# The last two batches of a two-layer transformer block: order of TensorE's work in the tail

## The diff under test

Four constants and the order of the statements in one loop of TensorE's program change, all in the tail. The value products move from the end of their position to the place between its maxima and its exponentials, and come one position later (`PV_LATER` 3 to 4). The position without maxima between batch 14 and batch 15 goes (`TAIL_GAP` 1 to 0), so the maxima of batch 15, and the splitting and transposing of its maxima, come one position earlier against its exponentials. In each of the first six positions of the tail two further products of 512 columns are made whose result nobody reads (`keep_clock`). `TURN_LATER = 1` only names a constant that was there.

```diff
-PV_LATER = 3
-TAIL_GAP = 1
+PV_LATER = 4
+TURN_LATER = 1
+TAIL_CLOCK = 6
+TAIL_GAP = 0
...
-    _here = [...("nm", _z) for _z in TAIL_GROUPS if tail_split(*_z) + 1 == _i and _i > 0]
+    _here = [...("nm", _z) for _z in TAIL_GROUPS if tail_split(*_z) + TURN_LATER == _i and _i >= TURN_LATER]
...
                         max_products(take_pair("max", b, k), k)
-                    if tail_exp(i):
-                        b, k = tail_exp(i)
-                        if k % GP == 0:
-                            wait_for(pe, nm_stacked, b, 32 * NG, 32 * (k // GP + 1))
-                        exp_products(take_pair("exp", b, k), k)
-                    for b, g in TAIL_GROUPS:
-                        if i == tail_split(b, g) + 1 and i > 0:
-                            wait_for(pe, nm_split, b, 2 * NG, 2 * (g + 1))
-                            turn_max_into(take_pair("nm", b, g), g)
                     if tail_pv(i):
                         b, k = tail_pv(i)
                         wait_for(pe, exp_done, b, PAIRS, k + 2)
...
                         pv_products(tail_values(b, k // GP), k, b % 2)
+                    if i < TAIL_CLOCK:
+                        wait_for(pe, read[2], NBATCH - 1, FILLS[2], FILLS[2])
+                        keep_clock(bank[2], 2)
+                    if tail_exp(i):
+                        b, k = tail_exp(i)
+                        if k % GP == 0:
+                            wait_for(pe, nm_stacked, b, 32 * NG, 32 * (k // GP + 1))
+                        exp_products(take_pair("exp", b, k), k)
+                    for b, g in TAIL_GROUPS:
+                        if i == tail_split(b, g) + TURN_LATER and i >= TURN_LATER:
+                            wait_for(pe, nm_split, b, 2 * NG, 2 * (g + 1))
+                            turn_max_into(take_pair("nm", b, g), g)
```

More of the change, by code:

```diff
@@ L188 @@
 for _i in range(TAIL_POSITIONS):
-    _here = [("max", tail_max(_i)), ("exp", tail_exp(_i))] + [("nm", _z) for _z in TAIL_GROUPS if tail_split(*_z) + 1 == _i and _i > 0]
+    _here = [("max", tail_max(_i)), ("exp", tail_exp(_i))] + [("nm", _z) for _z in TAIL_GROUPS if tail_split(*_z) + TURN_LATER == _i and _i >= TURN_LATER]
     for _kind, _z in _here:
```

## The computation

```python
# second layer, cut to its attention
xn = _layernorm(x)
q, k, v = heads(xn @ Wq.T), heads(xn @ Wk.T), heads(xn @ Wv.T)
q, k = rope(q), rope(k)
attn = softmax(einsum('bhnd,bhmd->bhnm', q, k) * scale)
out  = einsum('bhnm,bhmd->bhnd', attn, v)
x    = x + out + soft_tree_ffn(xn)
```

## Baseline

| what | value |
|---|---|
| time, median of 3 runs | 2036.47 us (2034.31 to 2038.08) |
| the profiled execution: time, span | 2037.77 us, 2036.0 us |
| PE busy | 1887.4 us (93%) |
| VectorE busy | 1417.5 us (70%) |
| ScalarE busy | 1064.6 us (52%) |
| GpSimd busy | 961.2 us (47%) |

### One profiled run, no edit

How to read it: one execution, slowest core, us unless ns; L and a number is a source line. 1 busy time by engine, 2 the same in 40 slices (tenths; PEclk the granted TensorE clock), 3 DMA queues, 4 the chain that set the end, 5 groups by cost and what they waited for, 6 DMA issues and landing times.

```text
span 2036.0 us, 32288 instructions
## 1 busy us (share of the span) xinstructions
PE 1887.4 (93%) x11174; PEld 1247.7 (61%) x11174; DVE 1417.5 (70%) x2458; ACT 1064.6 (52%) x1661; POOL 961.2 (47%) x1054
## 2 busy tenths in 40 slices
PE   3969899999999999999999999999999999999986
PEld 3857566666656666566666756566675666666522
DVE  9546676777767677766777766677776667777664
ACT  2332455645555464655556464555546556554566
POOL 4555446454354544445354453535544363553440
PEclk7989999999999999999999999999999999999989
DMA  3001001101010110101001010110101011010110
GB/s 117 1 12 43 31 32 38 38 27 43 32 49 32 34 39 30 40 31 52 32 31 40 31 39 33 45 37 26 45 30 43 33 40 40 23 47 31 35 59 27
DMA packets 60049, 75.71 MB, mean 37 GB/s; under 512 B 14065, under 2 KB 34544, under 8 KB 59888
## 3 DMA queue, kind: packets, MB, share of 16 engines
q1 hardware_dynamic: 58096, 71.55, 10.2%
q10 hardware_dynamic: 768, 1.05, 0.2%
q0 software_dynamic: 1024, 1.05, 0.2%
HBM read 13.83 MB, written 8.39 MB: 11 GB/s over the span
## 4 chain that ended last, share of the span: by engine, by line
PE 71%; DVE 9%; issue 5%; ACT 4%; POOL 1%; ACTq 0%; POOLq 0%; DVEq 0%
PE dense L365 11%; PE dense L366 9%; PE dense L367 9%; PE max L795 8%; PE pv L825 6%; DVE negm L1341 5%; PE dense L717 5%; PE exp L809 4%; PE dense L742 4%; PE dense L747 4%; PE dense L780 3%; PE dense L735 2%; DVE xnT L1154 2%; PE pv L847 2%; ACT pe_buf L1061 1%
## 5 line engine op out<-in xcount | busy, mean ns | idle before, releaser
L1341 DVE TENSOR_REDUCE negm<-max 128x2 f32<-128x1024 f32 x487 | 594.9, 1222 | 248.2 <-PE max L795 246.7
L1061 ACT ACTIVATE pe_buf<-exp 128x1024 f32<-128x1024 f32 x477 | 489.6, 1026 | 413.9 <-PE exp L809 403.3
L825 PE MATMUL pv<-pe_buf,V 128*17 128x512 f32 x1952 | 259.4, 603 | 1.0 <-ACT pe_buf L1061 0.9
L795 PE MATMUL max<-KS,QS 48*128 48x512 f32 x974 | 235.2, 479 | 25.9 <-DVE negm L1341 21.9
L809 PE MATMUL exp<-QS,KS 50*128 50x512 f32 x954 | 205.7, 426 | 12.6 <-ACT pe_buf L1061 7.6
L1398 POOL TENSOR_TENSOR hv<-hv,rcp 128x704 f32<-128x704 f32 x64 | 88.9, 1389 | 257.1 <-DVE rcp L1131 257.1
L795 PEld LDWEIGHTS max<-KS,QS 48*128 48x128 f32 x974 | 91.9, 185 | 175.8 <-issue 81.5
L365 PE MATMUL dense<-Wgu,qT 128*128 128x352 f32 x512 | 182.2, 356 | 1.1 <-DVE x L1194 1.1
L1402 POOL TENSOR_TENSOR hv<-hv,hc 128x704 f32<-128x704 f32 (+1 forms) x80 | 131.9, 1648 | 89.0 <-DVE hc L1140 89.0
L367 PE MATMUL dense<-Wgu,qT 128*128 128x352 f32 x512 | 165.3, 323 | 0.0
L366 PE MATMUL dense<-Wgu,qT 128*128 128x352 f32 x512 | 165.3, 323 | 0.0
(11 more groups left out here) (232 smaller groups left out, 4089.5 us busy)
## 6 DMA issues: line engine op xcount, KB each, us to landing
QS<-parts SPq DMA_DIRECT2D x768, 32.0 KB
KS<-parts SPq DMA_DIRECT2D x736, 32.0 KB
x<-in_L_attn_x SPq DMA_DIRECT2D x16, 512.0 KB, 4.0
out<-y SPq DMA_DIRECT2D x16, 512.0 KB, 3.0
QS<-nmT ACTq DMA_DIRECT2D x128, 8.0 KB
KS<-parts POOLq DMA_DIRECT2D x32, 32.0 KB, 2.3
y<-in_L_attn_W_qkv SPq DMA_DIRECT2D x1, 768.0 KB, 7.7
pq<-in_L_ffn_w_down SPq DMA_DIRECT2D x1, 704.0 KB, 8.6
```

Of the source, the lines that this page charges most:

```text
L795: last = nc.tensor.matmul(pair_bank[:, a, :], QS[r:r + KDATA, j, t * P:(t + 1) * P], KS[r:r + KDATA, j, :], start=True, stop=True)
L825: last = nc.tensor.matmul(into[q:q + D + 1, :], V1[:, par, m, h, :], pe_buf[:, v % NE, :], start=(m == 0), stop=(m == T - 1))
L1061: nc.scalar.activation(pe_buf[:, s:s + 2, :], pair_bank[:, :, :], ACT.Exp, scale=D ** -0.5).then_inc(exp_done, 1)
L1341: nc.vector.tensor_reduce(negm[:, g % 2, t, a:a + 2], pair_bank[:, :, :], AX.X, ALU.max, negate=True)\
```

## Measured

The kernel needs nearly the same time, 0.33% less.

The changed kernel took 2031.73 us (median of 9 runs, 2029.91 to 2032.81) against 2036.92 us for the kernel before (9 runs): ratio 0.9967, 95% interval 0.9952 to 0.9982. It is faster by about 5 us, less than half of the 13 us forecast.

What follows compares the result with a forecast made beforehand. The prediction took TensorE and VectorE waiting for each other in turn to bound the tail. About 10 us from batch 15's maxima, some 3 at the start and about nothing at the end made 13 off 2036.5: 2023.5 us, range 2018 to 2030.

Steps and rivals of the forecast that it cites:

- The step that failed: 0.64 us per pair of positions, 10 us in all: Batch 15's maxima in the tail: two positions fall from 3.24 to 2.6 us, 16 times 0.64, about 10 us.
- The term of about nothing for the end: Tail: the 1.40 us wait for GpSimd's split goes; exponentials after the last maxima get one position more, about as much.
- The term for the tail's start, 3 us: Tail's start: 4 to 5 us lost to low clock; unread products hold much of it, some 3 us of gain.
- The strongest way to the other side: Last batch's DMA stores or ScalarE's ring set the pace, clock falls anyway: slower, near 2041 us, chance 0.03.

## Afterwards

### Why the prediction was only partly right

**Direction and mechanism.** The prediction said that the value products, moved, would fill the time in which TensorE waits for VectorE's reductions. They do: in the stretch with the maxima of the last batch (32 positions) the profile shows 11.9 us of TensorE's waits for reductions before and none after. TensorE waits for ScalarE there instead, 7.4 us against 0.9. The kernel is faster, 2031.73 against 2036.92 us.

**The step that failed: 0.64 us per pair of positions, 10 us in all.** The prediction priced two positions at 2.6 us instead of 3.24, from two reductions (2.28 us) and TensorE's own work. They take 3.04 us. It followed only the loop that it took away. In the tail three double banks go round, and the maxima of a position need the bank of the exponentials of two positions earlier. With the value products ahead of the exponentials' products, they delay those, hence ScalarE's exponential, hence that bank. The new loop is maxima 0.50, value products 0.98, exponentials' products 0.45, ScalarE's exponential 1.03 us and 0.08 of handovers. The old loop was 0.50 + 0.98 + 0.45 us of the same products, VectorE's reduction of 1.24 and handovers. So the change swapped a reduction of 1.24 us for an exponential of 1.03 us in a loop that still holds the value products. **This is the main cause of the small gain**, and four kernels show it. With half of the exponentials left out (0.60 us each), two positions of the changed kernel took 2.61 us; with half of the scores left out of the reductions (0.69 us each) they still took 3.04. With the value products alone put back they took 3.24, and there leaving out half of the exponentials changed nothing (3.23). Over the 32 positions the move is worth 54.83 - 51.54 = 3.3 us, not 10. A fourth double bank was not tried.

**The term of about nothing for the end.** The prediction set one more exponential pair behind the last maxima against one wait of 1.40 us for GpSimd's split of the maxima. The waits for the split did go, both of them. Yet the stretch behind the last maxima grew from 22.23 to 24.40 us, so this term was +2.2 us instead of about zero. ScalarE takes 14 exponentials and makes three copies of outputs there instead of 12 and two (one of the 14 is of products made just ahead of the stretch), and its busy time rose by 2.28 us. The order of the value products is not the reason, since with them put back the stretch took 24.34 us; no run separates the exponentials from the copy. The other of the two waits stood in the middle stretch, where 56.59 - 54.83 = 1.8 us came off that the moved value products don't explain; no run shows which of the other edits won that.

**The term for the tail's start, 3 us.** It came out at 4.3 us (18.85 to 14.52 us up to the last batch's first maxima), with the clock at 1.00 instead of 0.64 of full speed, but the unread products, to which the prediction gave it, were hardly needed for that. Without them that stretch took 15.08 us, so 3.8 of the 4.3 us came off all the same. The clock was down there for about 4 us (0.59 from 1943.8 to 1948.0 us), and for 13 us in the kernel before (0.50 from 1941.8 to 1955.0). The stretch now ends with the DMA stores of the last batch's keys. In the six kernels whose start kept the full clock it took 14.2 to 14.6 us, with the gap or without it, and in five of them the first maxima waited for these stores. The prediction did not set this bound on its gain. The twelve unread products took 0.66 us a pair, 4.0 us in sum and not 3. What they are worth, 1.7 us by the medians, with intervals that overlap, shows behind that stretch: without them TensorE waits 1.99 us for the keys instead of 0.61, and works at half clock behind the wait.

**The sum.** Start -4.3, middle -5.1, end +2.2: the tail is 7.2 us shorter in the profiles, where 13 us were forecast. The start was better than forecast, the move of the value products fell short by 6.7 us, and the end went the other way. The two profiled executions differ by only 5.8 us, since the tail started 1.4 us later in the one after; that start scattered by 2.7 us among eight profiles, and the program ahead of it is the same. The medians moved by 5.2 us.

**Closing the gap was not a side matter.** The prediction spoke of it through one wait and one exponential pair. With the gap alone put back the kernel took 2038.3 us, 6.6 us more and no less than the kernel before. The later value products make each output's add later, and with the gap the add stands ahead of the next split on GpSimd; TensorE then waits 1.4 to 1.6 us for the split in every group of the last batch. A kernel with the gap and with the split ahead of the add was not run, so what the gap costs by itself stays open.

**The strongest way to the other side** was said to be the stores or ScalarE's ring of exponentials setting the pace while the clock falls all the same. The stores do end the tail's first stretch. ScalarE does set the pace in the middle, but not through its ring: what TensorE waits for is a double bank that the exponential has to free. That it would end slower was wrong, as this loop is still 0.2 us shorter than the old one and the clock held.

### What to carry to other kernels

When work is moved out of one loop of waits, write down the loops that it enters: for every buffer that is passed on, who must finish before it is free, and what stands ahead of that on the same queue. A period can come down to an engine's busy time (here 2.3 us of reductions in 3.24) only if the buffers are deep enough for the engines to run apart; with three double banks the next loop was 0.2 us behind. And a step that is moved by one position carries along all that follows it on other engines, so the order of their queues has to be checked too.

### What the runs showed of the hardware

The clock fell where it was not expected. In the kernel with half of the scores left out of the reductions the maxima waited 0.92 us for ScalarE, and the value products soon after took 1.77 and then 1.91 us instead of 1.05:

```profile
1985.43 0.50 PE L797 MATMUL max<-KS,QS 48*128 48x512 f32 x2 [0.92 <-ACT pe_buf L1066]
...
1986.78 1.77 PE L827 MATMUL dense<-pe_buf,V 128*17 128x512 f32 x8
...
1991.11 1.91 PE L827 MATMUL dense<-pe_buf,V 128*17 128x512 f32 x8
```

In the changed kernel the same maxima waited 0.94 us and the clock stayed at 1.00:

```profile
1987.15 0.50 PE L797 MATMUL max<-KS,QS 48*128 48x512 f32 x2 [0.94 <-ACT pe_buf L1066]
...
1988.50 1.05 PE L827 MATMUL dense<-pe_buf,V 128*17 128x512 f32 x8
```

What made the difference is not shown. "TensorE: Matmul & The Clock Gate" of the Trainium skill (Part 1, What's actually happening) knows two levels, 1.2 and 2.4 GHz; the trace agrees, with 1.91 against 1.05 us for the same eight instructions. Such a stretch, 17 us at a granted clock of 0.51, cost more than any single wait here: 57.10 us instead of 51.54 for the 32 positions of the last batch's maxima.
